# A graph network on one core: one-hots in 16 bits, queries in three bfloat16 parts, constant products on TensorE, additions woven between other work

**Profile.** One profiled execution on the slowest core, in us unless ns is written; L12 is line 12 of the kernel. 1 busy time (PEld: TensorE's weight loads), 2 busy tenths in 40 slices (PEclk: granted clock), 3 DMA queues, 4 the chain that ended last, 5 costly groups with the idle time before them and its releaser, 6 DMA issues. The chain is left out here.

```text
span 6370.8 us, 101303 instructions
## 1 busy us (share of the span) xinstructions
PE 4643.6 (73%) x23608; PEld 3847.5 (60%) x23609; DVE 3954.6 (62%) x9155; ACT 2024.1 (32%) x3608; POOL 2652.7 (42%) x2520
## 2 busy tenths in 40 slices
PE   5566666665566666665436675299999999999997
PEld 2344455442244444443115564199999998999996
DVE  5588888883577776776667777644444564443443
ACT  0222222221144444444420001244444443334332
POOL 0377777750077766662000000044444443334432
PEclk8799999997766666666556656599999999999999
DMA  0343343330266666653102332333434443333332
GB/s 20 98 115 115 115 115 116 113 90 21 88 175 176 172 167 166 167 166 111 60 24 85 94 95 79 99 140 147 148 138 148 146 170 131 115 112 137 134 126 81
DMA packets 539821, 751.09 MB, mean 118 GB/s; under 512 B 57983, under 2 KB 437278, under 8 KB 539614
## 3 DMA queue, kind: packets, MB, share of 16 engines
q1 hardware_dynamic: 456382, 517.43, 24.2%
q0 software_dynamic: 83232, 231.06, 13.4%
HBM read 586.87 MB, written 161.41 MB: 117 GB/s over the span
## 5 line engine op out<-in xcount | busy, mean ns | idle before, releaser
L2029 PE MATMUL ps<-moving,parts 128*128 128x384 f32 (+1 forms) x11662 | 2023.9, 332 | 79.0 <-POOL moving L1967 42.0
L2029 PEld LDWEIGHTS ps<-moving,parts 128*128 128x128 f32 x11662 | 1960.4, 189 | 111.7 <-issue 42.3
L1967 POOL CAST moving<-counts 128x1152 fp32r<-128x1152 uint8 (+1 forms) x833 | 945.8, 1136 | 2448.6 <-PE ps L2029 1246.3
L528 POOL DMA_INDIRECT arena<-table_kv,arena x1664 | 1684.6, 1012 | 653.0 <-issue 452.6
L2092 ACT ACTIVATE moving<-counts 128x1152 fp32r<-128x1152 uint8 (+1 forms) x714 | 727.4, 1024 | 908.0 <-PE ps L2029 898.4
L2235 DVE CAST moving<-counts 128x1152 fp32r<-128x1152 uint8 (+1 forms) x476 | 620.2, 1303 | 629.3 <-PE ps L2029 629.3
L291 ACT ACTIVATE counted<-ps 128x392 uint8<-128x392 f32 x1568 | 722.6, 498 | 354.6 <-DVE slots L272 180.4
L282 PE MATMUL ps<-by_place,by_lo 128*128 128x392 bf16 x1568 | 629.6, 524 | 149.5 <-DVE by_place L252 137.3
L272 DVE TENSOR_TENSOR slots<-slots,counted 128x196 uint16 x1568 | 409.1, 261 | 444.9 <-issue 201.1
L914 PE MATMUL ps<-arena 128*128 128x132 f32 x1664 | 396.2, 411 | 190.2 <-DVE arena L942 146.0
L814 PE MATMUL ps<-ident,arena 128*128 128x128 f32 x832 | 186.8, 364 | 434.6 <-DVE arena L540 424.2
(11 more groups left out here) (291 smaller groups left out, 4542.1 us busy)
## 6 DMA issues: line engine op xcount, KB each, us to landing
counts<-adjacency SPq DMA_DIRECT2D x105, 2352.0 KB, 8.5
adjacency<-slots SPq DMA_DIRECT2D x784, 98.0 KB
edge_values<-arena SPq DMA_DIRECT2D x208, 256.0 KB, 2.9
arena<-edge_values SPq DMA_DIRECT2D x208, 256.0 KB, 3.1
arena<-table_kv,arena POOLq DMA_INDIRECT x1664
counts<-adjacency SPq DMA_DIRECT2D x14, 1568.0 KB, 6.5
table_kv<-arena POOLq DMA_DIRECT2D x14, 896.0 KB, 4.8
rest<-table_norm SPq DMA_DIRECT2D x60, 192.0 KB, 5.6
```

Source lines behind the costliest of these rows:

```text
L528: pool.indirect_dma_start(m.ring4[r][:, k * 2 * D:(k + 1) * 2 * D], None, table, bass.IndirectOffsetOnAxis(m.src[:, j * HALF + k:j * HALF ...
L1967: pool.tensor_copy(to, of).then_inc(by_pool, 1)
L2029: mm = pe.matmul(m.bank(g % 2, n * P), d.parts[SOURCE[u]][:, s + q, t_, :], moving[:, q * n * P:(q + 1) * n * P], start=(s + q == 0 and t_ ...
```

**Starting point.**

| | before |
|---|---|
| median of three runs | 6376.59 us |
| profiled execution, its own time | 6372.58 us |
| its span in the trace | 6370.8 us |
| TensorE products, busy | 4643.6 us (73%) |
| TensorE weight loads, busy | 3847.5 us (60%) |
| VectorE (DVE) | 3954.6 us (62%) |
| ScalarE (ACT) | 2024.1 us (32%) |
| GpSimd (POOL) | 2652.7 us (42%) |
| TensorE's granted clock, mean | 0.82 |

**Computes.**

```python
# layer 0, attention with 8 heads of 16
Q, K, V = h @ Wq.T, h @ Wk.T, h @ Wv.T            # each (N, 8, 16)
s = exp(clip(einsum('ehd,ehd->eh', K[src], Q[dst]) / sqrt(16), -5, 5))[:, :, None]
h_attn = segment_sum(V[src] * s, dst) / (segment_sum(s, dst) + 1e-6)
x = batch_norm(h + h_attn @ Wo.T + bo)
y = batch_norm(x + relu(x @ W1.T + b1) @ W2.T + b2)
# layer 1, attention with 4 heads of 32, softmax over the edges of a destination
q, k, v = x @ Wq + bq, x @ Wk + bk, x @ Wv + bv
score = einsum(q[dst], k[src]) / sqrt(32)
p = exp(score - segment_max(score, dst)[dst])
out = segment_sum(v[src] * (p / segment_sum(p, dst)[dst]), dst)
beta = sigmoid(concat([out, x_r, out - x_r]) @ Wbeta)  # x_r = x @ Wskip + bskip
x = beta * x_r + (1 - beta) * out
# layer 2: four graph convolutions; layer 3: two GIN convolutions
```

**Change tried.** In `attend`, `score` and `sum_values` the one-hots are made as bfloat16 from float16 numbers. They are turned by a product with a 16-bit identity, and the queries are kept as three bfloat16 parts whose products are summed in float32; the two projections make the parts on ScalarE and VectorE. Where the sums need float32 one-hots, ScalarE converts them. `keep_warm` issues products of 512 columns with constant operands into a bank that the next products overwrite: seven per step in `attend`, eight in `score`, four in `sum_values`. The count's additions on VectorE stand between other operations, and register loads stand earlier than their use. `sum_values` uses four half-bank sets of sums in place of two sets of banks. The first projection is unrolled, with double buffers, and stores through SyncE's queue.

```diff
-def count_hot(dve, ct, c, r):
+def count_lo(dve, ct, c, r):
 
 
     wait(dve, ct.product, (c - 1) * HALF)
     dve.tensor_tensor(ct.by_lo[:, r % 2], ct.fours[:, 0:P, :], copies(ct.lo[:, ds(c * HALF, HALF)], 1, P), ALU.is_equal)
-    dve.tensor_tensor(ct.by_place[:, r % 2], ct.fours, copies(ct.place[:, ds(c * HALF, HALF)], 1, WIDE),
-                      ALU.is_equal).then_inc(ct.hot, 1)
+
+
+def count_place(dve, ct, c, r, first=0, last=WIDE):
+
+    n = slice(first, last)
+    return dve.tensor_tensor(ct.by_place[:, r % 2, n], ct.fours[:, n], copies(ct.place[:, ds(c * HALF, HALF)], 1, last - first),
+                             ALU.is_equal)
 
...
+def keep_warm(pe, ct, bank, n):
+
+    for _ in range(n):
+        pe.matmul(bank, ct.steady[:, 0:P], ct.steady, start=True, stop=True)
 
...
-def hits4(dve, m, r, first):
-
-    return dve.tensor_tensor(m.hit4[:, r], copies(m.number[:, :], 1, HALF),
-                             copies(m.local[:, ds(first, HALF)], 2, P), ALU.is_equal)
+def hits16(dve, m, ct, r, first):
+
+    return dve.tensor_tensor(m.hit16[:, r], ct.fours[:, 0:P, :], copies(m.local16[:, ds(first, HALF)], 1, P), ALU.is_equal)
+
+
+def turn16(pe, m, bank, r):
+
+    for k in range(HALF):
+        mm = pe.matmul(bank[:, k * P:(k + 1) * P], m.hit16[:, r, :, k], m.ident16, start=True, stop=True)
+    return mm
+
+
+def queries16(pe, m, parts, bank, h, at):
+
+    for k in range(HALF):
+        for n, part in enumerate(parts):
+            mm = pe.matmul(bank[:, k * P:(k + 1) * P], m.hitT16[:, h, k, :], part[:, ds(at[k] * D, D)],
+                           start=(n == 0), stop=(n == len(parts) - 1))
+    return mm
 
...
@@ -619,29 +664,28 @@
             regs = registers(nc, pe, "at0pe")
 
             def products(j, r):
+                pe.wait_ge(added, (j + 1) * HALF)
+                keep_warm(pe, ct, m.bank(0), 2)
+                pe.wait_ge(converted, j + 1)
                 pe.wait_ge(weighted, j + 1)
-                pe.wait_ge(added, (j + 1) * HALF)
                 for k in range(HALF):
-                    mm = pe.matmul(summed(k), m.hit4[:, r, k, :], m.msg[:, r % 2, k, :], start=True, stop=True)
+                    mm = pe.matmul(summed(k), m.hit[:, r % 2, k, :], m.msg[:, r % 2, k, :], start=True, stop=True)
                     mm.then_inc(used, 1)
                 pe.wait_ge(used, (j + 2) * HALF)
                 pe.sem_inc(free, 1)
 
             def turn(j, r):
+                wait(pe, copied, j - 1)
+                keep_warm(pe, ct, m.bank(4 + r % 2), 3)
                 pe.wait_ge(hit_ready, j + 1)
-                wait(pe, copied, j - 1)
-                for k in range(HALF):
-                    mm = pe.transpose(m.bank(4 + r % 2)[:, k * P:(k + 1) * P], m.hit4[:, r, k, :], m.ident[:, :])
-                mm.then_inc(turned, 1)
+                turn16(pe, m, m.bank(4 + r % 2), r).then_inc(turned, 1)
 
             def queries(j, h):
                 at = load_blocks(pe, regs, m, j * HALF)
+                wait(pe, multiplied, j - 1)
+                keep_warm(pe, ct, m.bank(6 + h), 2)
                 pe.wait_ge(copied, j + 1)
-                wait(pe, multiplied, j - 1)
-                for k in range(HALF):
-                    mm = pe.matmul(m.bank(6 + h)[:, k * P:(k + 1) * P], m.hitT[:, h, k, :],
-                                   m.q[:, ds(at[k] * D, D)], start=True, stop=True)
-                mm.then_inc(q_ready, 1)
+                queries16(pe, m, m.parts0, m.bank(6 + h), h, at).then_inc(q_ready, 1)
 
             def half(c, j, r):
...
-                act.activation(m.hitT[:, h], m.bank(4 + h).rearrange("p (k n) -> p k n", k=HALF), ACT.Copy).then_inc(copied, 1)
+                act.activation(m.hitT16[:, h], m.bank(4 + h).rearrange("p (k n) -> p k n", k=HALF), ACT.Copy).then_inc(copied, 1)
+
+            def convert(j, r):
+                act.wait_ge(hit_ready, j + 1)
+                wait(act, used, j * HALF)
+                act.activation(m.hit[:, r % 2], m.hit16[:, r].rearrange("p n k -> p k n"), ACT.Copy).then_inc(converted, 1)
...
                 if r % 2 == 0:
-                    count_hot(dve, ct, c + 1, r // 2 + 1)
+                    count_lo(dve, ct, c + 1, r // 2 + 1)
+                    if not first:
+                        count_add(dve, ct, c - 1, r // 2 + 1, 2, to, of)
+                    count_place(dve, ct, c + 1, r // 2 + 1).then_inc(ct.hot, 1)
+                    if not first:
+                        count_add(dve, ct, c - 1, r // 2 + 1, 3, to, of)
+                    ct.load(dve, count_regs, c)
                 else:
                     count_stored(dve, ct, c, r // 2)
-                if not first:
-                    to_count, of_count = ct.to(dve, count_regs, c if r % 2 else c - 1)
-                rows = m.ring4[r].rearrange("p (k n) -> p k n", k=HALF)
                 dve.wait_ge(q_ready, j + 1)
                 dve.wait_ge(gathered[r], before + 64 * i + 64)
-                prod = m.prod[:, :].rearrange("p (k n) -> p k n", k=HALF)
                 dve.tensor_tensor(prod, rows[:, :, 0:D],
                                   m.bank(6 + h).rearrange("p (k n) -> p k n", k=HALF), ALU.mult).then_inc(multiplied, 1)
-                add(0)
+                if r % 2:
+                    count_add(dve, ct, c, r // 2, 0, to, of)
+                else:
+                    add(0)
                 dve.wait_ge(multiplied, j + 1)
                 dve.tensor_reduce(raw[:, h], m.prod[:, :].rearrange("p (n c) -> p n c", c=C0), AX.X, ALU.add).then_inc(reduced, 1)
-                add(1)
+                add(0 if r % 2 else 1)
                 dve.wait_ge(reduced, j + 1)
 
                 lim = 5.0 * float(C0) ** 0.5
                 dve.tensor_scalar(raw[:, h], raw[:, h], lim, -lim, ALU.min, ALU.max).then_inc(clipped, 1)
-                add(2)
-                wait(dve, used, j * HALF)
-                hits4(dve, m, (r + 2) % 4, (j + 2) * HALF).then_inc(hit_ready, 1)
-                add(3)
-                if not first:
-                    for k in (0, 1) if r % 2 else (2, 3):
-                        count_add(dve, ct, c if r % 2 else c - 1, r // 2 if r % 2 else r // 2 + 1, k, to_count, of_count)
+                add(1 if r % 2 else 2)
+                wait(dve, converted, j - 1)
+                hits16(dve, m, ct, (r + 2) % 4, (j + 2) * HALF).then_inc(hit_ready, 1)
+                add(2 if r % 2 else 3)
+                if r % 2:
+                    count_add(dve, ct, c, r // 2, 1, to, of)
+                    add(3)
                 dve.wait_ge(weights_ready, j + 1)
                 dve.tensor_tensor(m.msg[:, h, :, 0:D].rearrange("p k (n c) -> p k n c", c=C0),
                                   rows[:, :, D:2 * D].rearrange("p k (n c) -> p k n c", c=C0),
                                   copies(m.msg[:, h, :, D:D + H0], 3, C0), ALU.mult).then_inc(weighted, 1)
-
...
 
+            def turn(j, r):
+                wait(pe, copied, j - 1)
+                keep_warm(pe, ct, m.bank(4 + r % 2), 4)
+                pe.wait_ge(hit_ready, j + 1)
+                turn16(pe, m, m.bank(4 + r % 2), r).then_inc(turned, 1)
+
             def queries(j, h):
-                pe.wait_ge(hit_ready, j + 1)
-                wait(pe, copied, j - 1)
+                at = load_blocks(pe, regs, m, j * HALF)
+                wait(pe, multiplied, j - 1)
+                keep_warm(pe, ct, m.bank(6 + h), 4)
+                pe.wait_ge(copied, j + 1)
+                queries16(pe, m, m.parts1, m.bank(6 + h), h, at).then_inc(q_ready, 1)
+
+            def half(j, r):
+                turn(j + 2, (r + 2) % 4)
                 for k in range(HALF):
-                    mm = pe.transpose(m.bank(4 + h)[:, k * P:(k + 1) * P], m.hit[:, h, k, :], m.ident[:, :])
-                mm.then_inc(turned, 1)
-                for k in range(HALF):
-                    count_product(pe, m, ct, j + AT_GROUPS, h, k, k, HALF)
-                at = load_blocks(pe, regs, m, j * HALF)
-                pe.wait_ge(copied, j + 1)
-                wait(pe, multiplied, j - 1)
-                for k in range(HALF):
-                    mm = pe.matmul(m.bank(6 + h)[:, k * P:(k + 1) * P], m.hitT[:, h, k, :],
-                                   m.q[:, ds(at[k] * D, D)], start=True, stop=True)
-                mm.then_inc(q_ready, 1)
-
+                    count_product(pe, m, ct, j + AT_GROUPS, r, k, k, HALF)
+                queries(j + 1, (r + 1) % 2)
...
-            def counts(c, r):
-                to, of = ct.to(dve, count_regs, c)
-                count_stored(dve, ct, c, r)
-                for k in range(HALF):
-                    count_add(dve, ct, c, r, k, to, of)
-
             def half(i, j, r):
-                count_hot(dve, ct, j + (AT_GROUPS + 1), r + 1)
-                wait(dve, turned, j)
-                hits(dve, m, (r + 1) % 2, (j + 1) * HALF).then_inc(hit_ready, 1)
+                c = j + AT_GROUPS
+                first = isinstance(j, int) and j == 0
+
+                def count(k):
```

(234 more changed lines are left out.)

186 lines of the change are left out of this document (92 added, 94 removed).

**Predicted.** GpSimd's gathers were to set the pace of the first attention stage and limit the score stage. Savings of 50, 150, 80, 90 and 40 us, less 10, sum to 400; less 30, about 6,010 us, range 5,890 to 6,180.

**Effect.** About level: a run takes 0.34% more time than it did.

The changed kernel takes 6395.87 us (median of nine runs, 6394.73 to 6405.26) against 6376.22 us before, beside it: 1.0034 times as long, 95% interval 1.0024 to 1.0044. It is slower by 0.3%, where 6% less was forecast.

What follows compares the result with a forecast made beforehand.

Steps and rivals of the forecast that it cites:

- I allow 50 us: First attention stage: shorter one-hots and earlier register loads on VectorE save 50 us, as GpSimd then sets the pace.
- from 5.92 to about 5.2 saves 150 us: Score stage: 16-bit one-hots and woven additions shorten a step from 5.92 to about 5.2 us, 150 us over 208 steps.
- The strongest way to slower: Score stage: clock not lifted, TensorE filling about 7.4 us per step against 5.92, kernel near 6,600 us; slower had chance 0.06.
- weaving should bring about 2.7, and 80 groups save 80 us: Remaining counts: woven additions cut a group from 3.68 to about 2.7 us, saving 80 us over 80 groups.
- about 90: Value sums: VectorE waited 117 us for TensorE; four banks' worth of slots and shorter one-hots save about 90 us.
- The two projections: Double buffering in the first projection gives some 40 us; the split of queries in the second costs 10 us.
- the 30 that were held back: Whole kernel: 30 us taken off the 400 us gain for added register loads, conversions on ScalarE and TensorE's longer queue.

**Why the prediction was wrong.**

**The main cause: in its new place VectorE's loop of the first attention stage has its instructions transferred again in every pass.** The change left the loop shorter, 291 recorded instructions in place of 302, but moved it in VectorE's program. Once per pass of eight steps the sequencer now stands for 3.4 us behind the branch and for 2.4 us three instructions on, and with each pass go five transfers of 8 KB on a queue of instructions. The same kernel with 16 more instructions ahead of the loop, and the same work, took 6252.55 us against 6395.87: 143 us for the place of the instructions, 133 of them in this stage (1378.8 to 1245.7 us); the queue of instructions had 100 transfers in place of 220. The kernel before, moved by 24 instructions and otherwise untouched, lost 78 us, had 217 transfers in place of 97 and got a stop of 3.0 us behind the branch. This alone turned a gain of 1.9% into a loss of 0.3%. The Trainium skill, in "Advanced Engine Details and Errata", section "ISA Cache", says that the cache of an engine's instructions has only two lines of 256 instructions each. The traces agree, if the second stop marks a boundary of such lines: then the loop begins three instructions ahead of a boundary and lies in three stretches of 256, as does the shifted loop of the kernel before, and the two loops without stops (302 instructions before, 291 with the shift) lie in two. That the kept instructions are replaced in this way is inferred from the count of instructions and those two shifts; no run varied the length of the loop.

**"I allow 50 us" for the first attention stage, with GpSimd setting the pace.** This step failed, in sign: the stage took 206 us more, and GpSimd issued a gather every 1.65 us in place of 1.36. The prediction had no term for the 133 us above, and the other 73 us were put too low: it counted what VectorE would save, took GpSimd as the next in line, and held only 30 us, for all stages, against register loads, conversions and TensorE's longer queue, which it added up for the score stage but not for this one. With the loop shifted the stage still took 1245.7 us against 1172.5, a step of 5.94 us against 5.60. Two kinds of step alternate. In one TensorE's queue sets the length: 5.60 us (5.44 before), of which the seven constant products are busy for about 2.0 and twelve query products for 1.37. With four query products in place of twelve, and VectorE's instructions unchanged, this kind fell to 4.65 us and the stage by 95 us, to 1150.3. In the other kind, in which VectorE also makes the two one-hots of a count, a step takes 6.29 us (5.76 before), and 6.30 with four query products: there TensorE waits for VectorE's one-hots, 0.27 us, and 1.29 with four query products. This kind holds some 55 of the 73 us. What made it longer is open. VectorE begins it with a wait of 1.6 us for a count's product of TensorE (122.4 us in 75 steps), which it hardly had before, and one of the additions woven into it waits for ScalarE; neither was tried alone. Without the constant products the stage did not get shorter (1267.0 us), because the granted clock fell from 1.00 to 0.66.

**The score stage: "from 5.92 to about 5.2 saves 150 us".** Right: it fell by 140 us, to 5.28 us per step, and GpSimd's gathers follow each other at 1.31 us. The 16-bit one-hots, the woven additions, the earlier register loads, and the turning and the query products that TensorE now issues two steps and one step ahead did it, together; they were not tried one by one. The constant products did not: without them the clock was 0.62 and the stage still took 1097.3 us.

**The strongest way to slower: the clock is not lifted and TensorE fills 7.4 us per step of the score stage.** Its condition did not come: the clock rose from 0.65 to 0.97. The loss came from another stage. What the constant products would cost at the low clock was not seen in any run.

**The remaining counts: "weaving should bring about 2.7, and 80 groups save 80 us".** Failed: 267.2 us before and 267.1 after. The 3.68 us were one pair of comparisons; the mean over 80 groups was 3.34 us (267.2 / 80). And the additions were woven so that the second half of the next group's comparison stands behind an addition, which waits for ScalarE's move of a count, which waits for the product, which waits for the comparison. VectorE's gaps moved, and the round of the engines kept its length. A group in the changed kernel:

```profile
3100.80 0.56 DVE L273 TENSOR_TENSOR by_place<-count_fours,count_place 128x784 bf16<-128x784 f16 x1
...
3101.45 0.56 DVE L273 TENSOR_TENSOR by_place<-count_fours,count_place 128x784 bf16<-128x784 f16 x1
...
3102.14 1.56 PE L309 MATMUL ps<-by_place,by_lo 128*128 128x392 bf16 x4 [1.59 <-DVE by_place L273]
3102.69 1.67 ACT L318 ACTIVATE counted<-ps 128x392 uint8<-128x392 f32 x4 [1.49 <-PE ps L309]
...
3102.98 0.26 DVE L293 TENSOR_TENSOR slots<-slots,counted 128x196 uint16 x1 [0.81 <-DVE slots L293]
```

TensorE (L309) waits 1.59 us for the comparison (L273), ScalarE (L318) 1.49 us for TensorE, and VectorE stands for 0.81 us before its addition (L293); none is busy all the time. What sets the round is read from this trace and was not tried.

**The value sums: "about 90".** Mis-sized: 26 us. VectorE's wait for TensorE went, from 102.7 us in 500 us of the stage to 16.2, but others took its place: VectorE was idle for 119 of 570 us before and for 123 of 545 after. The block numbers are now loaded in every step, not once in four, and VectorE stands before the first addition of each step for that load. The waits of the changed kernel between 3,430 and 3,930 us:

```profile
DVE arena L1032 <- issue: 68.1, 190, 0.4
...
DVE arena L1036 <- PE ps L1000: 16.2, 47, 0.4
```

That is 0.36 us (68.1 / 190) of a step of 2.63, 75 us over 208 steps. That the load is the reason is read from the order of its records; it was not tried.

**The two projections.** Right: 33.6 us less for the first (40 forecast), 5.5 more for the second (10 forecast).

Of the 386 us between 6,010 and 6395.87, the place of the instructions is 143, the first attention stage otherwise 123 (73 lost, 50 not gained), the remaining counts 74 (6 of the 80 are in the 143), the value sums 64 and the score stage 10; the 30 that were held back count against these. With the loop shifted the kernel still took 6252.55 us, above the range that ended at 6,180: the place of the loop decided the sign, and the range was missed without it.

**What to carry to other kernels.**

When a change adds or takes away instructions anywhere ahead of a long loop, look at the engine's sequencer at the branch that closes it, and at the count of instruction transfers; a stop of microseconds put down to "issue" that comes once per pass is the sign, and a few instructions more or less ahead of the loop are a test that costs nothing. Before counting on a faster engine, add up the queue of each other engine for one step of the same stage, the added instructions among it, and look for kinds of step that differ: here they alternate, and shortening TensorE's queue helped one of two. Products that only hold the clock up belong where TensorE sets the pace: in two of three stages here they raised the clock and changed no time.

**What the runs showed of the hardware that was not expected.**

- A loop of about 300 instructions on VectorE costs nothing or some 3 to 5 us per pass (77.7 and 133 us over 25 passes), by its place alone. The sequencer stood behind the branch for 0.22 us in the kernel before and in the changed kernel with its loop shifted, for 3.4 us, and 2.4 us a second time, in the changed kernel, and once for 3.0 us in the kernel before with its loop shifted.
- TensorE's granted clock in the first attention stage was 0.96 before the change, with TensorE busy for 69% of the time (618 of 900 us), and 0.66 with the 16-bit products and no constant ones, with TensorE busy for 76% (680 of 900 us). The busy share of the profile did not tell which of the two levels, 2.4 or 1.2 GHz, was granted for most of the time.
